# Cross-attention and a quantised feed-forward block: query and key rows by one load, row maxima split on GpSimd

## The chip, the cores and the metric

The kernel is one program on 1 core of one Trainium2 chip. The metric is the device time of one execution in microseconds (us): before the change 376.53 us, the median of 3 runs (376.08 to 379.98).

## What is computed

32 samples of 128 tokens by 128 features. Attention with 16 heads of width 8, whose queries come from the normalised x and whose keys and values come from the context; only the half of the tokens with the largest query norm (64 of 128, for each head) take part, the others get 0. Then a feed-forward block on the normalised result, with both inputs and weights rounded to a grid, a convolution of 3 taps along the tokens, and silu. Cut to what matters:

```python
q, k, v = split_heads(queries @ Wq + bq), split_heads(keys @ Wk + bk), split_heads(values @ Wv + bv)
_, idx = top_k(norm(q), L // 2)
scores = einsum('bhud,bhwd->bhuw', q_s, k_s) / sqrt(dk)          # only rows and columns in idx
context = einsum('bhuw,bhwd->bhud', softmax(scores), v_s)        # scattered back to idx
x = x + context @ Wo + bo
h = silu(depthwise_conv1d(bit_linear(layernorm(x), w1), conv_w, conv_b))
x = x + bit_linear(h, w2)
```

## The kernel before

The work is ordered by hand, one list of instructions for each engine, with semaphores between them. There are three stages.

**Projections** (some 5 to 87 us). The samples go in 8 groups of 4 (`NG`, `G`). For each group VectorE normalises x (`moments`, `tokens`; GpSimd has the power in `inv_std`), TensorE turns x and the context and multiplies by the weights (`stage1`), and ScalarE writes queries and keys as three bfloat16 parts (high, middle, low) into `qkp`, of which there are two, so that group g waits until the parts of group g-2 are stored. SP stores the six parts to a scratch tensor in DRAM (`store_parts`, 768 KB) and, when that has landed, loads them back in another layout (`load_products`): into `qop` and `kop`, in which 8 partitions belong to one head pair and each holds one part of the queries or keys, so that one matmul of depth 64 gives the products of the parts and extra terms. A load fills one row s of each 8, 16 partitions of 8 KB. There are 12 loads of 128 KB for each group, 6 for the queries and 6 for the keys, and the keys' loads of a group stand after the store of the next. The rows that no load fills are written beforehand by GpSimd (`clear_query` with a multiply by a mask of rows, `clear_key` with memsets). A row of the keys holds the mask of the chosen tokens (`mask_rows`, DMAs of SP), and two rows of the queries hold the negated row maxima as a high and a low part (`move_max`). Beside this VectorE chooses the largest norms in rounds (`select_round`).

**Attention** (87 to 252 us). The unit is 4 heads of one sample: 16 units for each group. An S unit (`s_unit`) is four score matmuls, of which VectorE takes the row maxima (`maximum`). A T unit (`t_unit`) is the four matmuls of the transposed scores, with the row maximum subtracted by the extra rows, of which ScalarE takes the exponential; `pv_of` multiplies with the values. `attend(s, t)` runs the 16 S units of group s beside the 16 T units of group t = s - 1; the first call has S units alone. Eight units are a phase: a pair p of samples, 16 in all. Between the S units of pair p and its T units, which come a phase later, lies this path: VectorE splits the maxima in two bfloat16 parts (`split`, two instructions on a 128x32 tile, after unit 0 of the next phase), TensorE turns them (`turn_max`, after unit 1), ScalarE copies them out (`maxima`, after the exponential of unit 2), and SP moves them by 4 DMAs into `qop` (`move_max`), for which the first T unit of the following phase waits (semaphores `nm_in`). TensorE and ScalarE take their instructions in order, so a wait there holds all that stands behind. In between, `natural` turns the attention results (two transposes for each sample), VectorE divides and masks them, `turn_ctx` and `project` apply Wo. GpSimd prepares the weights of the last stage in one go (`chain`, from 147 to 177 us).

The exponentials and the first `maxima` may not begin before `projections_over`, which among others waits for the stores of the last two groups, since `probs` lies where `qkp` was.

**Feed-forward** (252 to 375 us): not touched but for one wait.

## Time and profile before

| | |
|---|---|
| runs, median | 376.53 us (376.08 to 379.98) |
| the profiled execution's own time | 376.69 us |
| its span | 374.9 us |
| TensorE busy | 297.0 us, 79% |
| VectorE busy | 259.3 us, 69% |
| ScalarE busy | 197.4 us, 53% |
| GpSimd busy | 121.2 us, 32% |
| mean granted clock of TensorE | 0.913 |
| DMA, 0 to 110 us and after | 218 GB/s and 12 GB/s |

The span is from the first to the last instruction; 1.8 us of the execution lie around it. PE is TensorE, PEld its weight loads, DVE is VectorE, ACT ScalarE, POOL GpSimd, SP SyncE, and a q behind the name stands for the queue that issues DMAs. A busy share is a mean over stages that have different limits, so the stages are read one by one: the transfers in the first, the handing over between engines in the second, TensorE in the third. In a timeline a bracket at the end of a row is the time that the engine stood idle before it, and what ended that.

### The profile page before, as it was taken

To read this page: it belongs to the slowest core of one execution; us is meant where nothing else is said; L and a number is where in the kernel's file an instruction comes from. 1 tells how busy PE (TensorE), PEld (TensorE's weight loads), DVE (VectorE), ACT (ScalarE), POOL (GpSimd) and SP (SyncE) were. 2 spreads that over 40 slices of the span, in tenths; PEclk is the share of its full clock that TensorE was granted. 3 is DMA by queue.
4 is the path that set the end of the run, shared out by engine and by line. 5 is a ranking of instruction groups with operands and counts; after the bars stand their busy time and mean duration, and the time that the engine had idled before them with its cause. 6 is when DMAs were issued, how large, how long until landed. Compare 5 with 4: busy or idle time off the path is not lost.

```text
span 374.9 us, 8356 instructions
## 1 busy us (share of the span) xinstructions
PE 297.0 (79%) x3018; PEld 172.4 (46%) x3030; DVE 259.3 (69%) x806; ACT 197.4 (53%) x375; POOL 121.2 (32%) x123
## 2 busy tenths in 40 slices
PE   0775867666607988878889989968999999999964
PEld 0453544444304554544555546644455555555532
DVE  5545859866814778888887788765688779774542
ACT  1365465551004666666776677742355456447533
POOL 8979999986000003998000000111011011100000
PEclk9999698995555999999999999996999999999995
DMA  3597979979770000000000000000000100000100
GB/s 112 151 275 225 265 186 253 263 210 264 193 204 8 4 6 4 4 5 4 5 5 7 4 4 4 4 3 0 2 0 28 29 2 28 28 0 29 30 29 28
DMA packets 24204, 27.20 MB, mean 73 GB/s; under 512 B 4195, under 2 KB 21731, under 8 KB 22630
## 3 DMA queue, kind: packets, MB, share of 16 engines
q1 hardware_dynamic: 24166, 26.70, 26.2%
q8 instruction: 23, 0.38, 0.4%
q14 instruction: 15, 0.12, 0.1%
HBM read 17.90 MB, written 8.39 MB: 70 GB/s over the span
## 4 chain that ended last, share of the span: by engine, by line
PE 56%; DVE 17%; SPq 10%; issue 7%; DMA 4%; ACT 4%; POOL 0%; ACTq 0%; DVEq 0%
PE bank L1110 23%; SPq L241 7%; PE bank L980 7%; PE bank L951 7%; DMA x_all<-in_x_dram 4%; PE bank L994 3%; PE bank L869 3%; PE bank L1022 3%; DVE negmax L658 3%; PE bank L1130 2%; DVE xn L565 2%; PE bank L1120 2%; DVE ctxn L685 2%; DVE x_all L692 1%; PE bank L912 1%
## 5 line engine op out<-in xcount | busy, mean ns | idle before, releaser
L658 DVE TENSOR_REDUCE negmax<-bank 128x4 f32<-128x512 f32 x128 | 85.3, 686 | 39.2 <-PE bank L951 37.8
L444 ACT ACTIVATE probs<-bank 128x512 f32<-128x512 f32 x128 | 76.2, 598 | 53.0 <-PE bank L967 51.7
L1110 PE MATMUL bank<-w1t,xqT 128*128 128x512 f32 x192 | 89.6, 603 | 1.5 <-ACT xqT L493 1.1
L319 POOL TENSOR_TENSOR rstd<-vare,minus_half 128x4 f32<-128x4 f32 x16 | 17.0, 1060 | 145.3 <-DVE vare L561 145.1
L967 PE MATMUL bank<-qop,kop 64*128 64x128 bf16 x448 | 45.1, 224 | 10.6 <-DMA qop<-nmT 10.6
L951 PE MATMUL bank<-kop,qop 64*128 64x128 bf16 x448 | 47.6, 236 | 7.4 <-DVE negmax L658 6.3
L1110 PEld LDWEIGHTS bank<-w1t,xqT 128*128 128x128 f32 x192 | 37.3, 194 | 34.0 <-issue 33.0
L306 POOL TENSOR_SCALAR qop<-ones,q_rows 128x512 f32<-128x512 f32 x32 | 49.9, 1576 | 0.1
L980 PE MATMUL bank<-probs,v_all 128*18 128x128 f32 x1024 | 47.6, 282 | 0.7
L951 PEld LDWEIGHTS bank<-kop,qop 64*128 64x128 bf16 x448 | 27.1, 101 | 30.5 <-DVE negmax L658 18.6
L498 ACT ACTIVATE z<-bank 128x512 f32<-128x512 f32 x32 | 18.9, 591 | 29.2 <-PE bank L1110 29.2
L504 ACT ACTIVATE z<-z,zsc 128x512 f32<-128x512 f32 x32 | 21.2, 712 | 20.9 <-DVE zsc L767 20.9
L757 DVE TENSOR_REDUCE zmax<-z 128x1 f32<-128x512 f32 x32 | 21.7, 680 | 13.0 <-ACT z L498 12.9
L967 PEld LDWEIGHTS bank<-qop,kop 64*128 64x128 bf16 x448 | 25.8, 96 | 10.8 <-issue 10.8
L565 DVE TENSOR_SCALAR xn<-x_all,mv,rstd 128x128 f32<-128x128 f32 (+1 forms) x64 | 21.4, 431 | 8.7 <-POOL rstd L319 4.4
L980 PEld LDWEIGHTS bank<-probs,v_all 128*18 128x18 f32 x1024 | 20.2, 98 | 14.5 <-issue 5.6
L869 PE MATMUL bank<-ident,xn 128*128 128x128 f32 x32 | 6.1, 322 | 22.0 <-DVE xn L565 22.0
L784 DVE SCALAR_TENSOR_TENSOR osb<-bank,zout,x_all 128x128 f32<-128x128 f32 x32 | 9.0, 344 | 18.4 <-PE bank L1130 18.4
L509 ACT ACTIVATE zi<-bank 128x512 bf16<-128x512 bf16 x32 | 18.1, 597 | 5.2 <-PE bank L1120 5.2
L356 POOL TENSOR_SCALAR wtmp<-w_n,wsc 128x512 f32<-128x512 f32 x2 | 1.4, 696 | 57.0 <-PE bank L967 56.9
L556 DVE BATCH_NORM_STATS2 stats<-x_all 128x6 f32<-128x128 f32 (+1 forms) x64 | 13.8, 277 | 3.7 <-DMA x_all<-in_x_dram 3.6
L912 PE MATMUL bank<-xT,wqp 128*128 128x512 f32 x16 | 11.2, 785 | 6.1 <-ACT qkp L405 6.1
(128 smaller groups left out, 485.8 us busy)
## 6 DMA issues: line engine op xcount, KB each, us to landing
scr<-qkp SPq DMA_DIRECT2D x8, 768.0 KB, 4.4
qop<-scr SPq DMA_DIRECT2D x48, 128.0 KB, 3.6
kop<-scr SPq DMA_DIRECT2D x42, 128.0 KB, 3.8
ctx_sb<-in_ctx_dram SPq DMA_DIRECT2D x8, 256.0 KB, 5.1
out_dram<-osb SPq DMA_DIRECT2D x8, 256.0 KB, 2.3
qop<-nmT SPq DMA_DIRECT2D x64, 4.0 KB
kop_last<-scr SPq DMA_DIRECT2D x6, 128.0 KB, 3.0
x_all<-in_x_dram SPq DMA_DIRECT2D x2, 256.0 KB, 3.2
```

The source lines that it names most:

```text
L241: sp.dma_start((qop, kop)[f][g][s:128:ROWS, :, :].rearrange("p k t -> p (k t)"), scr[g, f, part].rearrange("(a k) t -> a (k t)", k=HP)).th ...
L306: pool.tensor_scalar(out_ap, ones[:, 0:1].broadcast_to([128, HP * GT // 2 // CHUNKS]), q_rows[:, 0:1], None, ALU.mult).then_inc(S["clear_o ...
L444: act.activation(probs[N % PRING][:, :], tbank[n % TRING][:, :], ACT.Exp, scale=SCALE).then_inc(S["exp_ok"], 1)
L498: act.activation(z[u][:, b, :], ybank[b][:, :], ACT.Silu).then_inc(S["z_ok"], 1)
L504: act.activation(z[u][:, b, :], z[u][:, b, :], ACT.Copy, bias=ROUND, scale=zsc[:, b:b + 1])\
L565: last = dve.tensor_scalar(dst[:, b * D:(b + 1) * D], x_all[:, bass.ds(g * GT + b * D, D)], mv[:, b, 0:1], rstd[:, b:b + 1], ALU.subtract, ...
L658: dve.tensor_reduce(negmax[N // 8 % 2][:, b % 2, h0:h0 + 7:2], sbank[N % SRING][:, :].rearrange("p (h k) -> p h k", h=4), AX.X, ALU.max, n ...
L757: dve.tensor_reduce(zmax[:, b:b + 1], z[u][:, b, :], AX.X, ALU.max, apply_absolute_value=True)\
L951: yield pe.matmul(sbank[N % SRING][:, i * T:(i + 1) * T], qop[s][rows, k, c], kop[s][rows, k, c], start=True, stop=True)
L967: yield pe.matmul(tbank[n % TRING][:, i * T:(i + 1) * T], kop[t][rows, k, c], qop[t][rows, k, c], start=True, stop=True)
L980: last = pe.matmul(pvbank[32 * i:32 * i + PAIR, half * T:(half + 1) * T], v_all[:, b * HP + 4 * half + i, VW * q4:VW * q4 + PAIR], probs[N ...
L1110: last = pe.matmul(ybank[b][:, :], xqT[u][:, b, tap:tap + T], w1t[:, tap, :], start=False, stop=(tap == TAPS - 1))
```

## The change

**The operands.** `qop` and `kop` become views of one tensor (`op_most`, `op_last`), and one DMA of 256 KB fills row s of both: 6 loads for each group (`PROD`), all after the group's store has landed. In the store's layout keys come first. All rows are cleared by memsets, queries with 0 and keys with ones; the one row of queries that needs ones is copied from the keys by new DMAs (`ones_rows`). The order on SP is new: x comes in pieces of one or two groups, the feed-forward weights after group 1, the loads of Wq and Wk ahead of the first context, x of group 1 behind bv.

**The row maxima.** `split` is on GpSimd, which goes through the 16 pairs and has a piece of the weight preparation behind each (`xbo`, `ternary`, `taps`, `bias_split`, `bias_row`). The four DMAs of `move_max` for pairs 0 to 3 (`EARLY`), and the DMAs of `mask_rows`, are issued by GpSimd. `turn_max` goes after unit 2, `maxima` after the exponential of unit 3.

**The results.** `ctxU` holds two samples; `natural` does four transposes once in a phase. `pv_of` comes in twos after each even unit.

```diff
-    PROD = 16 * 12
+    PROD = 16 * 6
+    EARLY = 4
...
-                for s, part in enumerate(((0, 0, 0, 1, 2, 1), (2, 1, 0, 0, 0, 1))[f]):
-                    sp.dma_start((qop, kop)[f][g][s:128:ROWS, :, :].rearrange("p k t -> p (k t)"),
-                                 scr[g, f, part].rearrange("(a k) t -> a (k t)", k=HP)).then_inc(prod_in[g], 16)
+                for s, (kpart, qpart) in enumerate(((2, 0), (1, 0), (0, 0), (0, 1), (0, 2), (1, 1))):
+                    of = scr[g, 0, kpart]
+                    part = H * HP * GT
+                    sp.dma_start(op[s:128:ROWS].rearrange("p f k t -> p f (k t)"),
+                                 bass.AP(of.tensor, of.offset, [[HP * GT, H], [(PARTS + qpart - kpart) * part, 2], [1, HP * GT]]))\
+                        .then_inc(prod_in[g], 16)
...
             for g in range(NG):
                 if g > 0:
                     store_parts(g - 1)
-                if g > 1:
-                    load_products(g - 2, 1)
                 if g + 2 < NG:
                     sp.wait_ge(S["cT_ps"], g + 1)
                     load_ctx(g + 2)
+                if g in (1, 3):
+                    load_x(g + 3, 2)
+                if g == 2:
+                    load_weights()
                 if g > 0:
-                    load_products(g - 1, 0)
-                if g % 2 == 1 and g >= 3:
-                    mask_rows((g - 3) // 2)
+                    load_products(g - 1)
+                if g == 4:
+                    ones_rows(0, 4)
             store_parts(NG - 1)
-            load_products(NG - 2, 1)
-            load_products(NG - 1, 0)
-            load_products(NG - 1, 1)
-            move_max(0)
-            mask_rows(NSETS - 1)
-            for p in range(1, NP):
-                move_max(p)
+            ones_rows(4, 3)
+            ones_rows(NG - 1, 1)
+            load_products(NG - 1)
+            for p in range(EARLY, NP):
+                move_max(sp, p)
...
+            for p in range(NP):
+                split(p)
+                if p < EARLY:
+                    move_max(pool, p)
+                if p == 0:
+                    mask_rows(NSETS - 1)
+                if p + 1 < NG:
+                    xbo(p + 1)
+                elif p < 9:
+                    ternary(w1f if p == 7 else w2_n[:, :], p - 7)
...
-                    if n % 8 == 2 and 0 <= p < NP:
+                    if n % 8 == 3 and 0 <= p < NP:
                         maxima(p)
...
+                    p = 2 * s + n // 8 - 1
+                    if n % 8 == 2 and 0 <= p < NP:
+                        turn_max(p)
                     if t is not None:
                         N, bt = UNITS * t + n, 4 * t + n // 4
-                        if i == 0 and N > 0:
-                            pv_of(N - 1)
                         if n % 8 == 5 and bt >= 3:
                             turn_ctx(bt // 2 - 1)
-                        if i == 2:
-                            if bt >= 1:
-                                natural(bt - 1)
+                        if n % 8 == 2 and bt >= 2:
+                            natural(bt // 2 - 1)
+                        if n % 8 == 7 and bt >= 3:
+                            project(bt // 2 - 1)
+                        if i % 2 == 0 and N > 0:
                             pv_of(N - 2)
                             pv_of(N - 1)
-                        if i == 3:
-                            if n % 8 == 7 and bt >= 3:
-                                project(bt // 2 - 1)
-                            pv_of(N - 1)
-                    p = 2 * s + n // 8 - 1
-                    if n % 8 == 1 and 0 <= p < NP:
-                        turn_max(p)
```

SP's queue from the last store of parts to the first move of maxima, before (scr is the scratch tensor, a name in brackets is a semaphore that the row waits for):

```order
L233 DMA scr<-qkp 128x6x512 [waits klo_ok,qlo_ok]
L241 DMA kop<-scr 16x4096 [waits clear_ok,part_st6]
L241 DMA kop<-scr 16x4096 x5
L241 DMA qop<-scr 16x4096 [waits clear_ok,part_st7]
L241 DMA qop<-scr 16x4096 x5
L241 DMA kop_last<-scr 16x4096 [waits clear_ok,part_st7]
L241 DMA kop_last<-scr 16x4096 x5
L259 DMA qop<-nmT 1x8x256 [waits nm_ok]
L259 DMA qop<-nmT 1x8x256 x3
```

and now:

```order
L266 DMA op_most<-scr 16x2x4096 [waits clear_ok,part_st6]
L266 DMA op_most<-scr 16x2x4096 x5
L255 DMA scr<-qkp 128x6x512 [waits klo_ok,qlo_ok]
L274 DMA op_most<-op_most 2x3x4096 [waits clear_ok]
L278 DMA op_last<-op_last 2x4096 [waits clear_ok]
L266 DMA op_last<-scr 16x2x4096 [waits clear_ok,part_st7]
L266 DMA op_last<-scr 16x2x4096 x5
L216 DMA op_most<-nmT 1x8x256 [waits nm_ok]
L216 DMA op_most<-nmT 1x8x256 x3
```

Nothing of the last group's loads stands ahead of its store any more but the six of group 6, and SP's first move is that of pair 4.

GpSimd from the addition of bo to x on, before:

```order
L342 TENSOR_TENSOR x_all<-x_all,bo_r 128x4096 [waits xn_ok,bo_in]
L356 TENSOR_SCALAR wtmp<-w_n,wsc 128x512 [waits part_st6,v_sb,part_st7,k_less2,t_done,v_ps,w_step,n_ps,klo_ok]
L357 TENSOR_SCALAR wtmp<-wtmp 128x512 [waits t_step]
L358 TENSOR_SCALAR w_n<-wtmp 128x512 [waits t_step]
L356 TENSOR_SCALAR wtmp<-w_n,wsc 128x512 [waits t_step]
```

and now, pair 0 and the beginning of pair 1:

```order
L341 TENSOR_TENSOR x_all<-x_all,bo_r 128x512
L418 CAST nmb<-negmax 128x2x16 [waits max_ok]
L420 TENSOR_TENSOR nmb<-negmax,nmb 128x2x16 [waits nm_hi]
L216 DMA op_most<-nmT 1x8x256 [waits nm_ok]
L216 DMA op_most<-nmT 1x8x256 x3
L336 DMA op_most<-negmask 1x32x128 [waits clear_ok,negm_ok]
L336 DMA op_most<-negmask 1x32x128
L336 DMA op_last<-negmask 1x32x128 [waits clear_ok]
L336 DMA op_last<-negmask 1x32x128
L341 TENSOR_TENSOR x_all<-x_all,bo_r 128x512
L418 CAST nmb<-negmax 128x2x16 [waits max_ok]
L420 TENSOR_TENSOR nmb<-negmax,nmb 128x2x16 [waits nm_hi]
```

The four moves of pair 0 and the four mask rows of groups 6 and 7 stand between the split of pair 0 and that of pair 1.

TensorE in a settled phase, from the end of unit 1 on, before (L951 and L967 are S and T matmuls, L1004 turns the maxima):

```order
L951 MATMUL bank<-kop,qop 128x128
L967 MATMUL bank<-qop,kop 128x128
L1004 MATMUL bank<-ident_b,nmb 32x128 [waits nm_ok,nm_lo]
L1004 MATMUL bank<-ident_b,nmb 32x128
L951 MATMUL bank<-kop,qop 128x128 [waits max_ok]
L967 MATMUL bank<-qop,kop 128x128 [waits exp_ok]
```

and now, from the end of unit 2 on (L992 and L1008 are S and T matmuls, L1041 turns the maxima, L910 turns the results):

```order
L992 MATMUL bank<-op_most 128x128
L1008 MATMUL bank<-op_most 128x128
L1041 MATMUL bank<-ident_b,nmb 32x128 [waits nm_ok,nm_lo]
L1041 MATMUL bank<-ident_b,nmb 32x128
L910 MATMUL bank<-ident,ctxU 128x128 [waits ctxn_ok,cU_ok]
L910 MATMUL bank<-ident,ctxU 128x128 x3
L1021 MATMUL bank<-probs,v_all 18x128 [waits cU_ok,exp_ok]
L1021 MATMUL bank<-probs,v_all 18x128 x3
L1021 MATMUL bank<-probs,v_all 18x128 [waits exp_ok]
L1021 MATMUL bank<-probs,v_all 18x128 x3
L992 MATMUL bank<-op_most 128x128 [waits max_ok]
```

The turning of the maxima has moved behind unit 2, and four transposes and two units of `pv_of` follow it before unit 3, behind whose exponential ScalarE's copy of the maxima now stands.

## Rows read from the trace of the kernel before

**Rows 1.** The page: a group of GpSimd; DMA issues, KB, us to landing.
```profile
L306 POOL TENSOR_SCALAR qop<-ones,q_rows 128x512 f32<-128x512 f32 x32 | 49.9, 1576 | 0.1
...
scr<-qkp SPq DMA_DIRECT2D x8, 768.0 KB, 4.4
qop<-scr SPq DMA_DIRECT2D x48, 128.0 KB, 3.6
```

**Rows 2.** Windows: us, busy PE PEld DVE ACT POOL, clock, DMA share, GB/s.
```profile
84.00:85.00 1.00, 0.81 (x3) 0.52 (x4) 0.00 (x0) 1.00 (x2) 1.00 (x1) 0.85 0.98 238
101.00:102.00 1.00, 0.27 (x3) 0.28 (x4) 1.00 (x2) 0.00 (x0) 0.00 (x0) 0.50 1.06 364
```

**Rows 3.** Timeline of SP's queue: start us, us, queue, line, what, count.
```profile
22.64 0.44 SPq L233 DMA_DIRECT2D scr<-qkp  x1
28.23 3.73 SPq L241 DMA_DIRECT2D qop<-scr  x6
...
97.76 0.53 SPq L233 DMA_DIRECT2D scr<-qkp  x1
98.38 4.44 SPq L241 DMA_DIRECT2D kop<-scr  x6
...
106.72 3.69 SPq L241 DMA_DIRECT2D kop_last<-scr  x6
110.45 2.73 SPq L259 DMA_DIRECT2D qop<-nmT  x4
```

**Rows 4.** Timeline of the projections: ScalarE and GpSimd.
```profile
16.80 0.69 ACT L424 ACTIVATE qkp<-bank,bq_c 128x512 bf16<-128x512 f32 x1 [3.17 <-DMA bv_r<-in_L_xattn_bv_dram]
...
12.68 1.04 POOL L319 TENSOR_TENSOR rstd<-vare,minus_half 128x4 f32<-128x4 f32 x1 [0.39 <-DVE vare L561]
...
81.21 8.83 POOL L342 TENSOR_TENSOR x_all<-x_all,bo_r 128x4096 f32<-128x4096 f32 x1
```

**Rows 5.** Timeline around the first transposed phases.
```profile
97.11 0.17 DVE L666 CAST nmb<-negmax 128x32 bf16<-128x32 f32 x1
...
102.10 0.37 ACT L460 ACTIVATE nmT<-bank 32x256 bf16<-32x256 bf16 x1 [16.27 <-DMA scr<-qkp]
...
114.47 0.26 PE L967 MATMUL bank<-qop,kop 64*128 64x128 bf16 x1 [10.60 <-DMA qop<-nmT]
...
116.17 0.40 PE L1004 MATMUL bank<-ident_b,nmb 128*32 128x128 bf16 x2 [0.69 <-DVE nmb L668]
...
117.67 0.36 ACT L460 ACTIVATE nmT<-bank 32x256 bf16<-32x256 bf16 x1
...
134.11 0.36 ACT L460 ACTIVATE nmT<-bank 32x256 bf16<-32x256 bf16 x1
...
142.32 0.36 ACT L460 ACTIVATE nmT<-bank 32x256 bf16<-32x256 bf16 x1
```

**Rows 6.** Chain of waits before the first transposed phase: start us, us, what.
```profile
112.56 1.78 DMA qop<-nmT
```

**Rows 7.** Timeline of one settled phase: TensorE, VectorE, ScalarE.
```profile
190.33 0.23 PE L967 MATMUL bank<-qop,kop 64*128 64x128 bf16 x1
...
191.00 0.23 PE L967 MATMUL bank<-qop,kop 64*128 64x128 bf16 x1
...
192.15 0.28 PE L1004 MATMUL bank<-ident_b,nmb 128*32 128x128 bf16 x2 [0.75 <-DVE nmb L668]
...
192.37 0.23 PE L967 MATMUL bank<-qop,kop 64*128 64x128 bf16 x1
...
192.69 0.44 PE L994 MATMUL bank<-ident,ctxU 128*128 128x128 f32 x2
...
193.32 0.36 ACT L460 ACTIVATE nmT<-bank 32x256 bf16<-32x256 bf16 x1
...
193.63 0.23 PE L967 MATMUL bank<-qop,kop 64*128 64x128 bf16 x1
```

**Rows 8.** Timeline of VectorE beside GpSimd's bias work.
```profile
165.37 0.87 DVE L666 CAST nmb<-negmax 128x32 bf16<-128x32 f32 x1
```

272 lines of the change are left out of this document (147 added, 125 removed).

## Prediction, made before the changed kernel had run

> **What bounds the kernel now.** I read the windows by stage first, then SP's timeline, the chain of waits, and one settled phase engine by engine. Three things are to be seen.
>
> The projections are bound by transfers. In a full microsecond of nothing but product loads the 16 DMA engines are 0.98 busy at 238 GB/s; with a store of parts in it the rate is 364 GB/s at a share of 1.06 [rows 2]. So a group's 12 loads of 128 KB (1.57 MB) take 1.57 / 0.238 = 6.6 us, and its 768 KB store about 2.2 us [rows 1, 2]. SP's issuing is close behind: six loads take it 3.7 to 4.4 us [rows 3]. From the first store (22.64) to the last (97.76) it is 10.7 us for each group. GpSimd is nearly full too, with 32 clearing instructions of 1576 ns [rows 1].
>
> The start of the transposed work is bound by SP's order. The store of the last group is issued at 97.76 and lands by 102.10, where ScalarE's first copy of the maxima ends a wait for it [rows 3, 5]. But the move of these maxima is issued at 110.45 only, behind 18 loads, and the first T unit runs at 114.47 after 10.60 us of waiting [rows 3, 5]: 4.0 us from the first issue, of which the last DMA has 1.78 from its start to its landing [rows 6].
>
> A settled phase takes 8.2 us (the copies of the maxima begin at 134.11 and 142.32 [rows 5]). In it TensorE waits 0.75 us for VectorE's split [rows 7], the wait that the change removes. What is late next? The copy of the maxima ends at 193.32 + 0.36 = 193.68, 3.35 us after the phase's first T unit at 190.33 [rows 7]. Adding 4.0 us for the moves gives 7.35: 0.85 us of slack in 8.2.
>
> **Term 1, the start of the T units: 0.** Gone are GpSimd's multiplies and half of SP's issues. Neither helps where the DMA engines are full, and the bytes are the same. All loads of a group now stand behind its store's landing. From the first of six issues to the next group's: data begin about 1 us later, run 6.6, the store's 2.2 follow (SP issued it long before), and it lands some 1 us after its data (the last store took 4.3 us from issue to landing, 2.2 of them data [rows 3, 5]): 10.8, near 10.9 with SP's own steps. The context and x of the next group fit in the gap of 2 us. The weights add about 1 us once, and `ones_rows(0, 4)`, 64 KB through only two partitions, about 2 (two of 16 engines at 238 / 16 = 15 GB/s each carry 32 KB; the store queues behind).
> The first store comes later, not earlier: ScalarE begins at 16.80, when bv has landed, and VectorE has by then long taken the statistics of group 1 (its power ran at 12.68) [rows 4]. Now x of group 1 is behind bv, so 3 us of statistics, power and normalising follow the landing instead. I take the first store at 24.7 for 22.64, landing at 29.0. The last lands at 29.0 + 7 x 10.9 + 1 + 2 = 108.3, against 102.1.
> ScalarE's copy then ends at 108.9. GpSimd issues four moves. The trace has no DMA issued by GpSimd. The nearest rows are SP's, 2.73 / 4 = 0.68 us each [rows 3], and GpSimd's own tiny power instruction, 1.04 us for 4 elements a partition [rows 4]; its 1.57 for a 128x512 multiply [rows 1] is the upper end. I take 1.05, as it is fixed work on that engine, and 1.3 from the last issue's end to the T unit (1.78 + 0.14 - 0.62). So 108.9 + 4.2 + 1.3 = 114.4, where it was 114.47. VectorE's part is not later: first split at 97.11 before [rows 5], 5 us later now with the store of group 5, which is 102.
> The Trainium skill (DMA: Bandwidth & Descriptors, section Latency and other measured facts) gives about 1 us to the first byte for a DMA issued by GpSimd and 0.6 for SP's. By that alone the start would be 0.4 us later.
>
> **Term 2, phases 0 to 3: +8.2.** Behind the moves of pair 0 (108.9 to 113.1) stand four mask rows (to 117.3), an eighth of the addition that took 8.83 us (to 118.4) [rows 4] and the split of pair 1, 0.7 with its waits (to 119.1). TensorE wants it 1.7 us after the first T unit (116.17 before [rows 5]) and waits in order, so T and S units, exponentials and maxima stand still for 3 us. The copy of pair 1 ended at 118.03, 1.9 after the turn. Now it has one unit more, 2.6, and ends at 121.7. Moves: 4.2 + 1.3, so phase 1 begins at 127.2 for 122.6 (114.47 + 8.2): +4.6.
> In each later phase the copy ends at: unit 0 with two units of `pv_of` instead of one, 0.67 + 0.35 (191.00 - 190.33); unit 1, 0.32; unit 2, 0.32; turn, 0.22; four transposes for two, 0.72, and `pv_of` 0.58 (together 0.94 from 192.69 to 193.63 with two transposes); then unit 3 to the end of the copy as unit 2 had it, 193.68 - 192.37 = 1.31. Sum 4.5; with some overlap at the ends 4.4 [rows 7]. With GpSimd's moves a phase is 4.4 + 5.5 = 9.9, +1.7, for phases 1 and 2. With SP's, phase 3, it is 8.4, +0.2. Together 4.6 + 1.7 + 1.7 + 0.2 = +8.2.
>
> **Term 3, ten settled phases: +2.** 4.4 + 4.0 = 8.4 for 8.2. The removed 0.75 us is handed back: the copy is one unit later and has more ahead of it, and the T unit waits for the DMAs instead. If the moves land sooner, the next limit is TensorE's own work, 8.2 - 0.75, about 7.5. Ends: -7 and +5.
>
> **Term 4: -1.5.** VectorE's cast beside GpSimd's bias work took 0.87 us [rows 8] where it takes 0.17 elsewhere (the first cast [rows 5]). It and the subtraction leave VectorE. GpSimd's own split takes its place off the path.
>
> **Term 5, the end: +1.5.** In the last phase with moves the copy's 1.0 to 1.1 us of delay counts in full. After the last unit comes one more unit of `pv_of` and a pair more of transposes, 0.4 [rows 7]. The feed-forward is unchanged, and its weights are prepared in pieces of at most 5 us in phases of 8, so they are ready.
>
> **Sum.** 0 + 8.2 + 2 - 1.5 + 1.5 = +10.2 on the profiled execution's 376.69 (span 374.9 and 1.8 around it), that is 386.9. That execution lies 0.2 over the median of 376.53. I say 387.
>
> **The rivals.**
> *GpSimd issues as cheaply as SP (not slower).* One mechanism, GpSimd's queue in phases 0 to 3, at 0.65 us a DMA. T units start at 108.9 + 2.6 + 1.3 = 112.8; masks end at 114.1, the split of pair 1 at 115.9, 1.4 late; phase 1 starts at 122.4, and phase 4 at +0.4 in all. Then 376.7 + 0.4 + 2 = 379. It decides from about 0.75 us downwards. For it: the descriptors are few. Against: even 4 elements a partition took GpSimd 1.04 us.
> *The joined loads run faster.* With queries and keys in one DMA the queues stay deep. At the store's 364 GB/s a group's loads take 4.3 us, the cycle is 8.6, and the last store lands at 92. Then VectorE's maxima are the limit: their first split was at 97.11 and comes some 5 us earlier, turn and copy take 3, the moves 5.5, so T units start at 100 to 101, -14, and the sum is 387 - 14 = 373. For it: a store shows that the engines can do 364. Against: the share is already 0.98 at 238.
> The Trainium skill (SBUF — State Buffer, section Door 1: The DMA port swizzle) says that bandwidth depends on how many of the 16 ports the partitions reach. Sixteen partitions 8 apart reach half of them, as before the change, so by it the joined load keeps its rate; the trace agrees, with 238 against 364 GB/s for the store through 128 partitions.
> *GpSimd is dearer, 1.6 us a DMA.* T units start at 116.6, the split of pair 1 ends at 123.5, phase 1 starts at 133.8, phases 1 and 2 take 12.1, and phase 4 is at +18.9: 398.
> *The change doesn't do what it says:* VectorE saves 0.4 us a phase, but if TensorE still waits at the turn for GpSimd, a phase stays 8.2 and more; the time is that of the forecast within 2 us, and only the row that waits differs.
>
> **How the numbers follow.** The forecast, 387, own range 382 to 392: 0.45. Cheap issues, 379: 0.2, of which 0.17 within 1%. Faster loads or a phase near 7.5, about 372: 0.17, nearly all faster. Dear issues or slower transfers, 398: 0.18. A measurement of this kernel tells about 1% (3.8 us) from no change. Faster by over 1%: 0.16; within 1%: 0.22; slower: 0.62. The range, 371 to 398, reaches to both outer rivals.
>
> **What would show it.** Right: stores of parts 10.5 to 11.5 us apart and the last landing near 108; a wait of TensorE at the turn of pair 1 of about 3 us, released by GpSimd; phases 1 and 2 near 10 us and later ones near 8.4, each beginning with a wait for nmT's DMAs. Wrong: stores under 10 us apart (faster loads), later phases under 8 us (moves landing sooner than 4.0 us after the copy), or moves of GpSimd under 0.8 us each.

## The result

The changed kernel takes 390.74 us, the median of 4 runs (389.70 to 393.77), and the kernel before, on the same chip, 377.94 us (4 runs, 376.08 to 379.98). The ratio is 1.037, 95% interval 1.032 to 1.042: slower. The forecast was 387.0 us, range 371 to 398, with 0.62 on slower. Here and below medians and ranges are of all executions, while ratios leave out those over 1.5% above the fastest of their kernel, so that the two need not agree to the last digit.

The profiled execution of the changed kernel took 389.84 us, with a span of 388.0 against 374.9 before. So 13.1 us are to be found. I cut the span at ScalarE's first exponential of each phase of T units (115.1 and 126.0 for phase 0), and for the start at TensorE's T unit just ahead of it:

| stretch | before | after | difference | forecast |
|---|---|---|---|---|
| start to the first T unit (term 1) | 114.47 | 125.41 | +10.9 | 0 |
| phases 0 to 3 (term 2) | 32.9 | 36.4 | +3.5 | +8.2 |
| phases 4 to 14 (terms 3, 4) | 93.2 | 92.0 | -1.2 | +0.5 |
| last phase and feed-forward (term 5) | 133.7 | 133.6 | -0.1 | +1.5 |

The sign and nearly the size came out, but from other places than forecast: that the total came so near is luck, as the last part shows.

### The profile page after: what moved, and what is told of

It is laid out like the page before. It is cut to its first block, busy times and chain, and to the rows that moved or that the text cites. A ratio compares the mean times of both kernels' runs of the same rounds, so it can differ in the third digit from the quotient of the medians.

```text
span 388.0 us, 8349 instructions
## 1 busy us (share of the span) xinstructions
PE 295.6 (76%) x3018; PEld 178.6 (46%) x3030; DVE 253.8 (65%) x774; ACT 195.8 (50%) x375; POOL 110.1 (28%) x192
## 3 DMA queue, kind: packets, MB, share of 16 engines
HBM read 17.90 MB, written 8.39 MB: 68 GB/s over the span
## 4 chain that ended last, share of the span: by engine, by line
PE 44%; DMA 26%; SPq 12%; DVE 6%; issue 5%; ACT 4%; POOL 2%; ACTq 0%; DVEq 0%
PE bank L1145 22%; DMA scr<-qkp 11%; DMA op_most<-nmT 8%; SPq L216 6%; DMA x_all<-in_x_dram 5%; PE bank L1021 5%; PE bank L910 5%; SPq L266 4%; PE bank L992 4%; PE bank L1008 2%; PE bank L1165 2%; PE bank L1155 2%; ACT nmT L511 2%; DVE xn L616 1%; POOL op_most L216 1%
## 5 line engine op out<-in xcount | busy, mean ns | idle before, releaser
L495 ACT ACTIVATE probs<-bank 128x512 f32<-128x512 f32 x128 | 74.1, 593 | 51.7 <-PE bank L1008 51.6
L1008 PE MATMUL bank<-op_most 64*128 64x128 bf16 x448 | 41.5, 226 | 22.9 <-DMA op_most<-nmT 22.9
L992 PE MATMUL bank<-op_most 64*128 64x128 bf16 x448 | 46.0, 237 | 9.1 <-DVE negmax L711 8.0
L1021 PE MATMUL bank<-probs,v_all 128*18 128x128 f32 x1024 | 45.5, 286 | 2.5 <-ACT probs L495 0.7
L992 PEld LDWEIGHTS bank<-op_most 64*128 64x128 bf16 x448 | 27.9, 102 | 27.9 <-DVE negmax L711 17.6
L1008 PEld LDWEIGHTS bank<-op_most 64*128 64x128 bf16 x448 | 26.6, 98 | 24.5 <-issue 16.1
L916 PE MATMUL bank<-qkp,neg_ib 128*128 128x512 bf16 x28 | 13.0, 513 | 22.0 <-ACT sq L477 11.3
L1021 PEld LDWEIGHTS bank<-probs,v_all 128*18 128x18 f32 x1024 | 22.0, 99 | 15.4 <-ACT probs L495 7.6
L616 DVE TENSOR_SCALAR xn<-x_all,mv,rstd 128x128 f32<-128x128 f32 (+1 forms) x64 | 24.3, 554 | 3.6 <-POOL rstd L345 3.5
L327 POOL MEMSET op_most<- 128x512 f32 x56 | 26.6, 525 | 0.1
L418 POOL CAST nmb<-negmax 128x32 bf16<-128x32 f32 x16 | 3.3, 209 | 71.0 <-DVE negmax L711 64.6
L475 ACT ACTIVATE qkp<-bank,bq_c 128x512 bf16<-128x512 f32 x8 | 5.5, 687 | 32.9 <-DMA scr<-qkp 24.0
L560 ACT ACTIVATE zi<-bank 128x512 bf16<-128x512 bf16 x32 | 18.1, 598 | 5.2 <-PE bank L1155 5.2
## 6 DMA issues: line engine op xcount, KB each, us to landing
x_all<-in_x_dram SPq DMA_DIRECT2D x3, 512.0 KB, 10.9
```

The source lines that it names most:

```text
L327: pool.memset(words[:, c * n:(c + 1) * n], v).then_inc(S["clear_ok"], 1)
L495: act.activation(probs[N % PRING][:, :], tbank[n % TRING][:, :], ACT.Exp, scale=SCALE).then_inc(S["exp_ok"], 1)
L616: last = dve.tensor_scalar(dst[:, b * D:(b + 1) * D], x_all[:, bass.ds(g * GT + b * D, D)], mv[:, b, 0:1], rstd[:, b:b + 1], ALU.subtract, ...
L992: yield pe.matmul(sbank[N % SRING][:, i * T:(i + 1) * T], qop[s][rows, k, c], kop[s][rows, k, c], start=True, stop=True)
L1008: yield pe.matmul(tbank[n % TRING][:, i * T:(i + 1) * T], kop[t][rows, k, c], qop[t][rows, k, c], start=True, stop=True)
L1021: last = pe.matmul(pvbank[32 * i:32 * i + PAIR, half * T:(half + 1) * T], v_all[:, b * HP + 4 * half + i, VW * q4:VW * q4 + PAIR], probs[N ...
```

## The profile after

**The projections.** SP's queue, at the first group and at the last ones (columns as in [rows 3]):

```profile
27.99 0.37 SPq L255 DMA_DIRECT2D scr<-qkp  x1
...
32.67 4.00 SPq L266 DMA_DIRECT2D op_most<-scr  x6
...
94.69 3.73 SPq L266 DMA_DIRECT2D op_most<-scr  x6
98.51 0.53 SPq L255 DMA_DIRECT2D scr<-qkp  x1
...
109.78 0.53 SPq L255 DMA_DIRECT2D scr<-qkp  x1
...
117.64 3.76 SPq L266 DMA_DIRECT2D op_last<-scr  x6
```

The first store is issued at 27.99 where it was 22.64 [rows 3]. From then on each store stands behind six loads that have just been issued, and the next six loads stand behind that store's landing. From the first landing (32.67, when its loads are issued) to the last (117.64) it is 85.0 us, 12.1 for each group. The page has it too: a store now takes 7.8 us from issue to landing, where it took 4.4 [rows 1]:

```profile
L327 POOL MEMSET op_most<- 128x512 f32 x56 | 26.6, 525 | 0.1
...
op_most<-scr SPq DMA_DIRECT2D x42, 256.0 KB, 6.0
scr<-qkp SPq DMA_DIRECT2D x8, 768.0 KB, 7.8
```

In the last groups, when a store lands, nothing is left in the queues until the loads arrive; in the earlier groups the context and x fill part of that time. The windows show it (columns as in [rows 2]): 2 us around a landing are all but empty, a microsecond of transfers runs at the rate of before, and from the first landing to the last the share is 0.92.

```profile
94.00:96.00 2.00, 0.00 (x0) 0.00 (x0) 0.00 (x0) 1.31 (x3) 0.48 (x1) 1.00 0.01 5
100.00:101.00 1.00, 0.62 (x9) 0.35 (x8) 0.35 (x1) 0.00 (x0) 0.00 (x0) 0.75 1.07 238
32.67:117.64 84.97, 52.62 (x273) 34.09 (x274) 52.16 (x202) 34.24 (x58) 32.02 (x60) 0.80 0.92 231
```

**The opening.** VectorE's timeline: x of group 1 has to be waited for for 8.71 us, and the four instructions that normalise it take 4.29 us.

```profile
16.98 0.87 DVE L607 BATCH_NORM_STATS2 stats<-x_all 128x6 f32<-128x128 f32 x4 [8.71 <-DMA x_all<-in_x_dram]
...
19.80 4.29 DVE L616 TENSOR_SCALAR xn<-x_all,mv,rstd 128x128 f32<-128x128 f32 x4 [1.22 <-POOL rstd L345]
```

GpSimd's timeline beside it:

```profile
19.66 3.78 POOL L327 MEMSET op_most<- 128x512 f32 x8
```

**The start of the T units.** ScalarE and TensorE (columns as in [rows 5]):

```profile
117.81 0.37 ACT L511 ACTIVATE nmT<-bank 32x256 bf16<-32x256 bf16 x1 [18.72 <-DMA scr<-qkp]
126.03 1.08 ACT L495 ACTIVATE probs<-bank 128x512 f32<-128x512 f32 x2 [7.85 <-PE bank L1008]
...
125.41 0.26 PE L1008 MATMUL bank<-op_most 64*128 64x128 bf16 x1 [8.61 <-DMA op_most<-nmT]
```

and GpSimd:

```profile
118.47 2.05 POOL L216 DMA_DIRECT2D op_most<-nmT  x4 [8.61 <-ACT nmT L511]
120.52 1.04 POOL L336 DMA_DIRECT2D op_most<-negmask  x2
...
123.76 0.21 POOL L418 CAST nmb<-negmax 128x32 bf16<-128x32 f32 x1
...
130.43 2.03 POOL L216 DMA_DIRECT2D op_most<-nmT  x4 [6.13 <-ACT nmT L511]
```

The copy of the maxima is at 117.81 for 102.10 [rows 5]. GpSimd issues the four moves in 2.05 us, 0.51 each and not 1.05. Yet the T unit comes 7.24 us after the copy's end (118.17 to 125.41): the moves were issued from 0.8 us after SP had begun to issue the six loads of group 7 (117.64) on, and share the queues with them. The split of pair 1 begins at 123.76, before the first T unit, so TensorE's turn never waits for it.

**A settled phase.** ScalarE's copy, and the T units that begin this phase and the next:

```profile
199.31 0.36 ACT L511 ACTIVATE nmT<-bank 32x256 bf16<-32x256 bf16 x1
...
195.53 0.21 PE L1008 MATMUL bank<-op_most 64*128 64x128 bf16 x1 [0.83 <-DMA op_most<-nmT]
...
203.61 0.21 PE L1008 MATMUL bank<-op_most 64*128 64x128 bf16 x1 [0.73 <-DMA op_most<-nmT]
```

The phase is 8.08 us. Its copy ends at 199.67, 4.14 after the T unit that began it; 3.94 later the moves have landed and the next T unit runs. Where the phase began with nothing to wait for and stood 0.75 us at the turn [rows 7], the turn waits no longer and a wait of 0.7 to 0.8 us for the moves stands at the head of the phase. In the table of waits, in us in total, times and longest:

```profile
PE bank L1008 <- DMA op_most<-nmT: 22.9, 14, 8.6
```

## The experiments

Theory A: the start is later because of the order on SP, that is, the late first store and then a chain in which landing, loads and next store follow one another. Theory B: a settled phase is the path from copy over moves to T unit, on whichever engine the split is. Theory C: already in the kernel before the T units wait for SP's order alone. Each had a rival. Each median is of one chip, with the kernel before on the same chip at 376 to 377 us; ratios are to that kernel.

**The opening order.** In the changed kernel SP opens as before: x of group 0, context 0, Wq, Wk, Wv, x of group 1, the biases, context 1, the rest of x, the weights.

```diff
-            load_x(0, 1)
-            for dst, src in ((wq_sb, Wq), (wk_sb, Wk)):
...
-            load_ctx(0)
-            sp.dma_start(wv_sb[:, :], Wv).then_inc(S["wqk_in"], 16)
+            load_x(0, 1)
+            load_ctx(0)
+            for dst, src in ((wq_sb, Wq), (wk_sb, Wk), (wv_sb, Wv)):
...
+            load_x(1, 1)
```

> The changed kernel with SyncE's opening loads in the order of the kernel before (x0, context 0, Wq, Wk, Wv, x1, the biases, bv, context 1, all later x in one, the last stage's weights early). Theory A (the T units start 10.9 us later because the first store is late and each group then serialises landing, loads, next store): the first store is issued about 23 us instead of 28.0, the cycle of 11 to 12 us stays, and the first exponential comes at about 121 instead of 126.0, total 385 to 387. Rival (the DMA engines' bytes set everything, the gaps fill up): the start stays within 1 us of 126 and the total near 390. Rival (the memsets of GpSimd beside VectorE's normalising are what delays the first store): the first store comes about 26.

Measured: 381.53 us (376.38 to 384.95, 10 runs), ratio 1.007 (1.002 to 1.011). SP's queue:

```profile
22.78 0.38 SPq L254 DMA_DIRECT2D scr<-qkp  x1
...
103.20 0.53 SPq L254 DMA_DIRECT2D scr<-qkp  x1
```

The first store is 5.2 us earlier and the first exponential at 119.6 for 126.0. The cycle stays, (103.20 - 22.78) / 7 = 11.5 us. So the start comes 6.4 us sooner. But other versions below, with the change's opening and its memsets, have the first store either at 25.6 to 25.7 or at 27.9 to 28.1, so up to 2.4 us of this is chance of an execution. The total fell by more than the start; the same edit on another base gave 3.3 us (the last run), and the executions of this version scatter over 8 us, so I take 3 to 6 us from the start and not 9.

**The loads one group later.** In the changed kernel each group's products are loaded behind the store of the next group, as the keys' were before.

```diff
                 if g > 0:
-                    load_products(g - 1)
+                if g > 1:
+                    load_products(g - 2)
...
             ones_rows(NG - 1, 1)
+            load_products(NG - 2)
             load_products(NG - 1)
```

> The changed kernel, with the six product loads of a group moved behind the store of the next group, so that a load never waits for a store that has just been issued. Theory A (the queues run dry for some 2 us after each landing): the cycle from store to store falls from 12.1 to about 9.5 to 10.5 us, the last store is issued at about 97 to 100 instead of 109.8 and the T units start 6 to 10 us earlier than 126.0, less some 5 us for group 6's loads, which then stand ahead of group 7's; total about 383 to 388. Rival (the joined loads are slower, or engines are saturated): the cycle stays at 11.5 to 12.1, and with two groups of loads at the end the start is later by some 5 us, total 394 to 396.

Measured: 381.72 us, ratio 1.011 (1.003 to 1.018). Stores and loads on SP:

```profile
28.07 0.37 SPq L255 DMA_DIRECT2D scr<-qkp  x1
...
93.93 0.37 SPq L255 DMA_DIRECT2D scr<-qkp  x1
97.91 3.77 SPq L266 DMA_DIRECT2D op_most<-scr  x6
106.66 3.71 SPq L266 DMA_DIRECT2D op_last<-scr  x6
```

From the issue of one store to that of the next it is (93.93 - 28.07) / 7 = 9.4 us for 11.7, and the same 50 us (45 to 95) hold, first in the changed kernel, then here:

```profile
45.00:95.00 50.00, 31.29 (x148) 21.22 (x148) 29.22 (x119) 22.00 (x37) 25.53 (x48) 0.85 0.92 231
```

```profile
45.00:95.00 50.00, 34.88 (x168) 22.72 (x168) 29.89 (x121) 25.72 (x43) 25.73 (x49) 0.88 1.05 253
```

The same loads move more bytes a second, so neither their form nor full engines alone set the cycle of 12 us; the time in which the queues ran low around each landing was part of it. The 9.4 us flatter the order, though: when the last store is issued here, the loads of two groups are still to come, where it was one. From the first landing to the last it is 73.9 us (32.73 to 106.66) for 85.0, and a group's 1.57 MB, at 253 GB/s 6.2 us, have been put off out of it; some 5 us are left as the gain of the order. The copy stood at 106.8, 11 us sooner. But 12 loads were then ahead of the moves of pair 0, and the first exponential came 11.75 us after the copy, at 118.9, where the changed kernel has 7.86 us.

**Multiplies for memsets.** In the changed kernel GpSimd clears the same tiles by a multiply with a constant.

```diff
-                        pool.memset(words[:, c * n:(c + 1) * n], v).then_inc(S["clear_ok"], 1)
+                        pool.tensor_scalar(words[:, c * n:(c + 1) * n], ones[:, 0:1].broadcast_to([128, n]), v, None, ALU.mult).then_inc(S["clear_ok"], 1)
```

> The changed kernel, with the rows cleared by GpSimd multiplies of the same tiles instead of memsets. If GpSimd's memsets hold VectorE's normalising (4.3 us where 1.1 are usual): the normalising of groups 0 and 1 falls below 2 us and the first stores come 2 to 3 us earlier, with the T units 1 to 3 us earlier and a total of 388 to 390. Rival (VectorE is held by any work of GpSimd on the port, or by late data): no change of the normalising, and the multiplies, which take two to three times a memset, make it the same or 1 us slower.

Measured: 398.09 us, ratio 1.055 (1.046 to 1.063). Groups of GpSimd and VectorE's normalising of group 1:

```profile
L327 POOL TENSOR_SCALAR op_most<-ones 128x512 f32<-128x512 f32 x56 | 82.2, 1494 | 0.1
...
19.76 1.53 DVE L617 TENSOR_SCALAR xn<-x_all,mv,rstd 128x128 f32<-128x128 f32 x4 [1.23 <-POOL rstd L345]
```

The normalising of group 1 falls from 4.29 to 1.53 us, and the first store is issued at 25.92 for 27.99. This doesn't show that the multiplies brought it forward: with memsets the same four instructions took 2.06 us in three other executions (the copy one unit earlier, and the two versions with moves ahead of loads), and the first store there was at 25.57 to 25.73. What is shown is that the long normalising and the late store go together: 4.29 or 4.30 us and 27.87 to 28.07 in the other three. At 1494 ns each, where a memset took 525, the multiplies then hold up GpSimd's power for the next group, which stands behind eight of them; VectorE waits for it, and the start is at 133.4.

```profile
DVE xn L617 <- POOL rstd L345: 25.1, 6, 7.7
```

The kernel before cleared by 32 multiplies and 32 memsets, so what the change gained by memsets alone this run doesn't show.

**All moves by GpSimd.** In the changed kernel `EARLY = 16` for 4.

> The changed kernel, with all 16 moves of the maxima issued by GpSimd (EARLY = 16). Theory B (a settled phase is set by the path from the copy of the maxima over the moves to the T unit): SyncE's moves take 4.35 us from the copy to the first T unit, GpSimd's took 3.95 in an undisturbed place, and a wait for GpSimd's weight pieces may hold some; phases of 8.07 us fall to about 7.6 to 7.7 and the total by 4 to 5 us, to 385 to 387. Rival (TensorE or VectorE sets the phase): phases stay at 8.07 and the total at 390. Rival (the pieces of weight preparation on GpSimd delay the moves): phases of 8.5 to 10 us from pair 7 on, and a total of 392 to 400.

Measured: 405.64 us, ratio 1.076 (1.071 to 1.082), above even the second rival's 392 to 400. Two things at once. Where GpSimd had little else (phases 4 to 6) the phase fell to 7.67 to 7.69 us from 8.08, since its moves took 3.95 us for 4.35: theory B. From pair 7 on, where weights are prepared, the phases took 11.4, 10.3, 11.9, 10.1 and 9.5 us. GpSimd there, and the wait at TensorE's turn:

```profile
182.74 1.96 POOL L379 TENSOR_SCALAR wtmp<-wtmp 128x512 f32<-128x512 f32 x1
...
186.35 0.21 POOL L418 CAST nmb<-negmax 128x32 bf16<-128x32 f32 x1
...
191.13 2.15 POOL L216 DMA_DIRECT2D op_most<-nmT  x4 [4.24 <-ACT nmT L511]
```

```profile
PE bank L1041 <- POOL nmb L420: 8.7, 4, 2.8
```

With the moves ahead of it, a piece of 4.4 us makes the next split late, TensorE waits at the turn for it, and copy and moves follow late. Both the theory and its second rival were true, in different phases.

**The copy one unit earlier.** In the changed kernel, one number:

```diff
-                    if n % 8 == 3 and 0 <= p < NP:
+                    if n % 8 == 2 and 0 <= p < NP:
                         maxima(p)
```

> The changed kernel, with ScalarE's copy of the maxima after the exponential of unit 2 instead of unit 3 of a phase. Theory B (settled phases of 8.08 us are set by the path exponential 3, copy, moves of 4.35 us, T unit): the copy comes up to 0.9 us sooner, the phases fall to 7.4 to 7.7 us and the wait of TensorE for the moves shrinks or goes; T(5) to T(15) falls from 82.7 to about 78 us and the total to 385 to 387. Rival (TensorE's own work of about 8 us sets the phase and its wait is a matter of where the slack stands): phases stay at 8.0 to 8.1 and the total at 390.

Measured: 369.50 us, ratio 0.984 (0.977 to 0.991), that is 21 us less than the changed kernel and more than expected. Settled phases are 7.07 us; phases 0 to 3 took 29.5 for 36.4, phases 4 to 14 80.4 for 92.0; the start was 2.0 earlier in this execution. ScalarE, and the waits of TensorE:

```profile
184.06 0.36 ACT L511 ACTIVATE nmT<-bank 32x256 bf16<-32x256 bf16 x1
185.07 1.09 ACT L495 ACTIVATE probs<-bank 128x512 f32<-128x512 f32 x2 [0.65 <-PE bank L1008]
```

```profile
PE bank L1008 <- DMA op_most<-nmT: 9.7, 2, 8.8
```

Of 14 waits for the moves 2 are left, and 8.8 of their 9.7 us are the start's. The 21 us are not all of one kind. Of the 18.5 us that the profiled executions differ by in phases 0 to 14, phases 1, 2, 4 and 10 give 9.3; delays that stood there in the changed kernel, told of in the last part, are gone at the copy's new time, and the granted clock is 1.00 from phase 1 on, with TensorE busy for 20.8 of the 22.4 us of phases 1 to 3. The other eleven give 9.2, at most 1.0 each. Theory B holds: the moves' wait set the phase, a unit of the path is worth a whole unit (8.07 - 7.07 = 1.0), and TensorE can do a phase in 7.07 us, not the 7.5 that I had put as its floor.

**Early moves in the kernel before.** SP issues the moves of pair 0 ahead of group 7's loads and those of pair 1 between its queries and keys.

```diff
             load_products(NG - 2, 1)
+            move_max(0)
             load_products(NG - 1, 0)
+            move_max(1)
             load_products(NG - 1, 1)
-            move_max(0)
             mask_rows(NSETS - 1)
-            for p in range(1, NP):
+            for p in range(2, NP):
```

> The kernel before, with SyncE's first two moves of the maxima taken out from behind the last product loads: the move of pair 0 ahead of the loads of group 7, that of pair 1 between its queries and its keys. Theory C (the T units of the kernel before start late because of the order on SyncE alone): the move of pair 0 is issued at about 103 to 104 us, the first T unit runs at about 107 to 108 instead of 114.5, and the total is 369 to 372. Rival (the move's four small DMAs queue behind loads that are under way, or the second pair's maxima are late because they need keys of a later group): the start comes 1 to 3 us earlier or pair 1 gives it back, total 374 to 377.

Measured: 371.41 us, ratio 0.986 (0.981 to 0.991).

```profile
102.33 2.73 SPq L259 DMA_DIRECT2D qop<-nmT  x4
...
109.93 2.73 SPq L259 DMA_DIRECT2D qop<-nmT  x4
```

The first exponential is at 107.0 for 115.1; 1.1 us come back in phases 0 to 3. Theory C holds.

**GpSimd's part alone.** The kernel before with the split on GpSimd and a piece of weights behind each, the turn after unit 2, the copy after the exponential of unit 3; all moves on SP, everything else as before.

```diff
-                    ps = 2 * s + n // 8 - 1
-                    if n % 8 == 0 and 0 <= ps < NP:
-                        split(ps)
...
+            for p in range(NP):
+                split(p)
+                if p < 7:
+                    pass
+                elif p < 9:
+                    ternary(w1f if p == 7 else w2_n[:, :], p - 7)
...
-                    if n % 8 == 2 and 0 <= p < NP:
+                    if n % 8 == 3 and 0 <= p < NP:
                         maxima(p)
```

> The kernel before, with the change's GpSimd part alone: GpSimd splits the maxima with a piece of weight preparation behind each, the turn after unit 2, the copy after the exponential of unit 3; all moves stay with SyncE and loads, clearing and results as before. If the changed kernel's loss is the start of the T units (terms 1 and 2), this has the start of before (114.5, first exponential 115.1), settled phases of 8.1 to 8.3, and a total within 2 us of before, 375 to 379. Rival (the split on GpSimd is itself a loss: phases of 8.5 to 9 us, from pieces that delay it): 380 to 386. Rival (moving the split off VectorE is a gain of 0.5 us a phase): 368 to 372.

Measured: 372.90 us (371.48 to 377.56, 10 runs), ratio 0.991 (0.988 to 0.994): a small gain, between the two expectations. The first exponential is that of before (114.4 for 115.1), settled phases are 7.86 us for 8.21, and three phases beside the larger pieces of weights take 9.1 to 10.5. TensorE's wait is now for the moves, 18.1 us of which 12.1 at the start:

```profile
PE bank L984 <- DMA qop<-nmT: 18.1, 7, 12.1
```

So GpSimd's split was no cause of the loss.

**Both, and the copy at unit 2.** The kernel before with the last two edits, but the copy after the exponential of unit 2.

> The kernel before with both: the moves of pairs 0 and 1 issued early by SyncE, the split on GpSimd, the turn after unit 2 and the copy after the exponential of unit 2. If theories B and C hold and add up: start at 107 to 108, phases of 7.5 to 7.8, total 362 to 368. Rival (phases stay at 8.1 or the copy, one unit sooner, makes ScalarE wait for the turn): 369 to 372, the same as the early moves alone.

Measured: 361.25 us, ratio 0.960 (0.954 to 0.966). Start at 107.3, settled phases of 7.56. Against the changed kernel with the copy moved, 7.07, the phase is 0.49 us longer; what differs in it is the treatment of the results, in pairs of samples there. Comparing two kernels with several differences, I take this as likely, not as shown.

**Moves ahead of loads.** In the changed kernel SP waits for the landing of the moves of pair 0 ahead of group 7's loads; then the same with the loads one group later.

```diff
             ones_rows(NG - 1, 1)
+            wait_moved(sp, 0)
             load_products(NG - 1)
```

> The changed kernel, with one wait more on SyncE: the loads of group 7's products are issued when GpSimd's four moves of pair 0 have landed, not ahead of them. If the moves of pair 0 lose 3.9 us behind these loads (7.86 us from the copy's end to the first exponential, where later moves of GpSimd took 3.95), that path falls to about 4.0 to 4.3 us, the first exponential comes at about 122 instead of 126.0 and the total is 386 to 387. Rival (the other four DMAs, those of the mask rows, or GpSimd's own issue are what is slow): 7 to 8 us stay and the total is 390. Rival (the loads, 4 us later, are late for their S units): the start gains and a later phase gives it back; S units of group 7 are some 90 us away, so this is not expected.

Measured: 387.22 us, ratio 1.025 (1.016 to 1.033).

> The changed kernel with both: each group's product loads one group later, and those of groups 6 and 7 behind the landing of the moves of pair 0. With the later loads alone the copy of pair 0 stood at 106.8 and the T units 11.75 us behind it. If the two causes add up, the cycle from store to store is 9.4 us, the copy stands at about 106.8 and the first exponential at about 111 to 111.5 instead of 126.0, and the total is 374 to 376. Rival (the later loads only moved the wait, and something else, such as the maxima of pair 0, is late next): the start at 114 or later, the total 377 or more.

Measured: 379.15 us (377.20 to 383.37, 10 runs), ratio 1.007 (1.003 to 1.011). ScalarE in the second of them:

```profile
102.19 0.37 ACT L513 ACTIVATE nmT<-bank 32x256 bf16<-32x256 bf16 x1 [13.40 <-DMA scr<-qkp]
106.77 1.08 ACT L497 ACTIVATE probs<-bank 128x512 f32<-128x512 f32 x2 [4.21 <-PE bank L1010]
...
111.10 0.36 ACT L513 ACTIVATE nmT<-bank 32x256 bf16<-32x256 bf16 x1
...
122.24 0.60 ACT L497 ACTIVATE probs<-bank 128x512 f32<-128x512 f32 x1 [7.30 <-PE bank L1010]
```

In both, the path from the end of the copy to the first exponential fell to 4.2 us, from 7.86 and 11.75. And in both it was given back one pair later: the loads now started when the moves of pair 0 had landed, and those of pair 1 ran into them, 6.4 us and 10.8 us after their copy, so that phase 0 took 11.1 and 15.5 us. With the loads one group later the start was at 106.8, 19 us before the changed kernel's, and the total only 11.6 us lower. The first expectation (loads 4 us later harm nobody) was wrong in what it looked at: not their S units are near, but the next moves in the same queues.

**A faster version.** From this: the opening of before, the copy at unit 2, loads of groups 0 and 1 in the projections, and the others in halves, each behind the moves of a pair.

```diff
-                if g > 0:
+                if 0 < g <= 2:
                     load_products(g - 1)
...
-            load_products(NG - 1)
-            for p in range(EARLY, NP):
-                move_max(sp, p)
+            for p in range(NP):
+                if p < EARLY:
+                    wait_moved(sp, p)
+                else:
+                    move_max(sp, p)
+                if 2 + p // 2 < NG:
+                    load_products(2 + p // 2, range(3 * (p % 2), 3 * (p % 2) + 3))
```

> A version made from what the runs showed: the changed kernel with the opening loads of before, the copy of the maxima after the exponential of unit 2, and of the product loads only those of groups 0 and 1 in the projections; those of groups 2 to 7 are issued in halves of three, each behind the moves of one pair, in phases 0 to 11, where the DMA engines are 0.02 to 0.03 busy. If the transfers set the pace of the projections, the cycle of the stores falls from 11.5 to 8 to 9 us (768 KB of store and the context are left), the last store is issued at 79 to 87 instead of 103.2 and the T units start at 90 to 100; phases stay at 7.1 to 7.5 us, and the total is 340 to 352. Rival (the chain of ScalarE, TensorE and VectorE for the parts, about 9.4 us a group as with the later loads, sets the pace as well): start at 97 to 100, total 348 to 354. Rival (loads beside the moves delay the T units by 1 to 2 us in each of the twelve phases): total 355 to 362.

Measured: 347.15 us (345.19 to 349.12), ratio 0.922 (0.916 to 0.929): faster than both kernels. Windows of projections, start and phases:

```profile
30.00:90.00 60.00, 42.93 (x228) 27.09 (x226) 41.49 (x174) 33.37 (x56) 31.64 (x58) 0.91 0.58 163
90.00:101.00 11.00, 6.76 (x46) 3.93 (x46) 10.01 (x30) 0.37 (x1) 4.58 (x11) 0.50 0.02 3
102.00:160.00 58.00, 54.58 (x1105) 34.48 (x1104) 48.82 (x92) 45.10 (x95) 25.89 (x43) 0.96 0.48 116
```

The DMA engines are 0.58 busy in the projections and 0.48 in the phases, and the phases stay at 7.07 us: loads in halves behind the moves disturb nothing. The start is at 101.9, later than the expectation's 90 to 100 and its rival's 97 to 100, and the total within the expectation's 340 to 352. In the 11 us before it VectorE is busy for 10.0, and the copy waits for TensorE's turn:

```profile
96.20 0.37 ACT L512 ACTIVATE nmT<-bank 32x256 bf16<-32x256 bf16 x1 [11.44 <-PE bank L1042]
```

So with the transfers gone VectorE's maxima of pair 0, between which the rounds of `select_round` stand, are the limit, as far as this one trace tells.

**The same without the later loads.** The changed kernel with the opening of before and the copy at unit 2.

> The changed kernel with two of the three edits of the last version: the opening loads of before, and the copy of the maxima after the exponential of unit 2; the product loads stay in the projections. It tells how much of the last version's 347 us comes from the later loads. If opening and copy are independent: 369.5 less the 9 us that the opening alone gave, 360 to 363, with the T units at 117 to 120 and phases of 7.1 us; the later loads are then worth 13 to 16 us. Rival (the opening's gain was partly chance of the execution, whose first store varies by 2.3 us): 364 to 366.

Measured: 366.20 us (365.43 to 366.92), ratio 0.974 (0.970 to 0.978): nearer the rival's 364 to 366 than the 360 to 363. The opening order is worth 3.3 us here (369.50 - 366.20), and the later loads, in halves, 19.1 us (366.20 - 347.15).

## Why the prediction was right, and where it was not

**Term 1, the start: 0 forecast, +10.9 measured.** This is the step that failed, and it has three parts.
- The first store. I had "24.7 for 22.64"; it was 27.99. Its way was right (x of group 1 is behind bv and is waited for), but the size was off: VectorE's normalising took 4.29 us instead of 1.1. In three of the six profiled executions with this opening and memsets it took 2.06 us and the store came 2.3 us sooner, and with the opening of before the store came 5.2 sooner. At the landing it is +3.7 (32.67 for 29.0).
- The cycle. I had "10.8, near 10.9 with SP's own steps", plus 3 us for weights and ones rows, 79.3 from first to last landing; it was 85.0. The step behind it was that data follow a landing after 1 us and then run at full rate, with context and x in the gap. In fact even the last two groups, which have neither, took 11.3 and 11.7 us (94.69 to 105.97 to 117.64), with the queues empty for 1.6 and 1.7 us before their loads, and the share over all was 0.92. This is +5.7. The loads one group later gave some 5 us of it back by order alone.
- Copy to T unit. I had 5.5 us as 4 x 1.05 and 1.3. The issue was 2.05, so the term's price was twice too high, and yet 7.24 us passed, since the moves share the queues with group 7's loads. I had looked at who issues the moves and not at what is in the queues. It is +1.7. To the first exponential it is 7.86, and was 4.2 without those loads. The sum, 3.7 + 5.7 + 1.7, is 11.1 for the 11.0 by which 125.41 missed 114.4.

**Term 2: +8.2 forecast, +3.5 measured.** The stall of 3 us at the turn of pair 1 didn't come. It rested on 1.05 us for a DMA of GpSimd; at 0.51 the split was done at 124.3, before the first T unit. Phases 1 and 2, forecast 9.9, were 9.5 and 10.0, but not for the reason given: the issue was 2.1 us cheaper, which by itself makes them 7.8, as the 7.7 of phases 4 to 6 in the run with all moves by GpSimd confirm. Two other things made up for it. The first is a late landing. TensorE's row at the start of phase 2 ends 2.25 us of idle:

```profile
143.17 0.21 PE L1008 MATMUL bank<-op_most 64*128 64x128 bf16 x1 [2.25 <-DMA op_most<-nmT]
```

Its moves were issued from 138.10 to 140.12, and the same four took 3.95 us from the copy to the exponential at pair 1 and 5.77 here. The last landed at 143.03, 2.9 us after its issue, for 1.08 at pair 1, with queues nearly empty (share 0.03). The packets of the trace show what ran there: one of 16 KB in the queue that the page calls instruction, from 140.41 to 141.81.

```profile
q8 instruction: 23, 0.38, 0.4%
```

Of the 32 packets of each of the last two moves 30 had run by 140.85, and the two left of each ran at 141.80, as it ended. Over all the changed kernel's versions, such a packet began within 0.3 us of the end of GpSimd's last issue in 11 pairs after pair 0, and the last move landed 2.0 to 2.9 us after its issue in all of them; in the other pairs it took 1.1 to 1.8, but for the two behind loads. That the two shared one of the 16 DMA engines is the likely reason, not a shown one. It cost pair 2 1.8 us and pair 3 1.2.

The second is the clock. The granted clock fell to 0.50 (1.2 GHz) in phase 2, 1.7 us after the end of that idle of 2.25 us, and again in phase 4, where TensorE had just stood idle for 1.42 us; in the 10.7 us ahead of the first fall it had been busy for 8.2. Between and after them the clock was 1.00 (2.4 GHz).

```profile
144.90:148.20 3.30, 3.30 (x45) 2.09 (x45) 1.91 (x5) 1.34 (x4) 0.00 (x0) 0.50 0.00 0
...
162.00:165.30 3.30, 3.30 (x45) 2.17 (x39) 2.31 (x4) 2.06 (x4) 0.14 (x1) 0.50 0.00 0
```

In phase 2 the copy ended 5.23 us after the phase's T unit, where phases 1 and 3, at the full clock, have 4.14: +1.1. So that the sizes of phases 1 and 2 agree with the forecast is luck. With the copy one unit earlier they took 7.2 and 7.1. Of the prediction's own signs of being wrong, moves of GpSimd under 0.8 us each came true, and its sign of being right, a wait at the turn of pair 1, didn't.

**Term 3: +2 forecast, about -1 measured.** The mechanism was the one named: "the T unit waits for the DMAs instead". The sizes: copy's end 4.14 us after the T unit for 4.4, moves 3.94 for 4.0; together 8.08 for 8.4. Against 8.21 before, that is -0.1 for each phase. "TensorE's own work, about 7.5" was too high: 7.07 without the wait.

**Terms 4 and 5.** VectorE's stretched cast left: phases 7 and 8, before 9.73 and 8.39 us where a settled one is 8.21, are now 8.07 like the others, -1.7 for -1.5. Phases 4 and 10 took 1.3 and 0.7 us more than the others. In phase 4 it is the halved clock above, before the copy, while GpSimd is idle. In phase 10 it is SP's fourth move, whose issue took 1.32 us (217.86 to 219.18) instead of 0.63. The end was unchanged (-0.1 for +1.5): before, the last phase with moves, which the table has in the row above, was 9.36 us and it is 9.28 now.

**The rivals.** "GpSimd issues as cheaply as SP" was true in its price, 0.51 us against the 0.66 of SP's moves here (2.63 for four, in the settled phases), and its 379 us didn't come, because term 1 failed the other way. So misses cancel in the total: +10.9 where nothing was expected, -4.7 in term 2, -3.3 in terms 3 to 5. The range held by that luck; the mechanism was right in terms 3 and 4. With the right issue price and no more, the forecast would have been 379. "The joined loads run faster" was false in the changed kernel, and true that less than full use was made of the queues: 253 GB/s over 50 us with the same loads in another order. The Trainium skill (DMA: Bandwidth & Descriptors, section Latency and other measured facts) had by itself put GpSimd's moves 0.4 us later; here the T unit runs 1.2 us after GpSimd's last issue of pair 1 (132.46 to 133.67) and 1.3 after SP's in a settled phase (194.26 to 195.53), so the traces show no such difference from issue to use; pairs 2 and 3 took 3.1 and 2.4 us, for the reason given under term 2.

## What to carry to other kernels

Where one queue's order couples two streams, follow one item round the loop (landing, issue, queue behind what was just issued, landing): a rate at full use tells nothing if each step waits for the one before. A small DMA on which an engine waits belongs ahead of large loads in the queues, and the loads in pieces small enough to be gone before the next small one. When a wait is removed, look at what else ends on the same path; here one unit's earlier copy was worth 21 us, more than the whole change had moved, of which 1.0 us a phase is the path itself.

## What the runs showed of the hardware

- GpSimd issued a DMA of 4 KB in 0.51 us, SP the same in 0.66 to 0.81 (2.63 and 3.22 us for four).
- GpSimd's memset of a 128x512 tile in float32 took 525 ns, its multiply of the same tile 1494.
- Beside the memsets VectorE's four normalising instructions of group 1 took 2.06 or 4.29 us in different executions, 1.11 with nothing beside them, and 1.5 to 2.5 beside multiplies. The Trainium skill (SBUF — State Buffer, section Who interferes with whom) says that a tensor_scalar of VectorE may take the port pair that it shares with GpSimd, and that one then blocks the other for a whole instruction; the trace agrees in that VectorE is held, but in the changed kernel the first of its four took 3.72 us, through most of eight memsets (3.78 us together) and not one.
- A packet of 16 KB in the queue named instruction (0.9 to 1.5 us each) beside small moves went with a landing 2.0 to 2.9 us after GpSimd's last issue, for 1.1 without.
- In the last version the granted clock was 0.50 (1.2 GHz) in the 11 us before the phases, in which TensorE was busy for 6.8, and 0.96 in the 58 us after, in which it was busy for 54.6.
